# Expert tiles of 256 slots in place of 512 in the two sparse mixture stages

### What does this kernel compute?

```python
x = x + 0.5 * L0_ffn(norm(x)); x = x + L0_attn(norm(x)); x = x + 0.5 * L0_ffn(norm(x))
x = x + 0.5 * L1_ffn(norm(x)); x = x + L1_attn(norm(x)); x = x + 0.5 * L1_ffn(norm(x))

def L1_ffn(xf):                      # xf: 2048 x 128, inner width I = 512, E = 8 experts, K = 2
    logits = relu(xf @ Wr1 + br1) @ Wr2 + br2
    gates = softmax(logits)
    tg, ti = top_k(gates, K)
    tg = softmax(tg / K)
    out = silu(xf @ Ws1 + bs1) @ Ws2 + bs2            # shared expert, all tokens
    for e in range(E):
        h = silu(xf @ We1[e] + be1[e]) @ We2[e] + be2[e]
        out = out + sum(tg * (ti == e))[:, None] * h
    return out
```

### Which lines change?

Tiles hold 256 slots. Each expert keeps one fixed tile; there are 15 overflow tiles, so 23 in all, and four buffers for overflow weights. The ring of gathered rows has four places in place of three and the ring of split inputs three in place of two; the order of the tiles, and of TensorE's turns between the products, is set anew. The shared expert's blocks keep 512 columns.

```diff
 TOP = 2
 STATIC = E
-SPARE = E - 1
-SLOTS1 = 512
+SLOTS1 = 256
+SPARE = TOP * TOK // SLOTS1 - 1
+ROWS1 = SLOTS1 // P
+X_RING = 4
 TABLE = (STATIC + SPARE) * SLOTS1 // P
 UNITS1 = BLOCKS + STATIC + SPARE
 
-TILE_ORDER = [n // 2 + STATIC * (n % 2) for n in range(STATIC + SPARE)]
+TILE_ORDER = [0, 1] + [v for n in range(6) for v in (STATIC + 2 * n, STATIC + 2 * n + 1, 2 + n)] + list(range(STATIC + 12, STATIC + SPARE))
 FIRST_SPARE = BLOCKS + TILE_ORDER.index(STATIC)
...
+def width(w):
+
+    return 512 if w < BLOCKS else SLOTS1
...
-SPARE_RING = 3
+SPARE_RING = 4
...
-        y_t = over("y_turned", "ei", 0, [P, 2, 4, C], F32)
-        x_t = over("x_rows", "ei", 12288, [P, 3, 4, C], F32)
-        xh = over("x_high", "ei", 18432, [P, 2, 512], F32R)
-        xl = over("x_low", "ei", 22528, [P, 2, 512], F32R)
-        y_s = over("y_cols", "ei", 26624, [P, 2, 512], F32)
-        spare_at = [("normed", 0), ("normed", 4 * TOK), ("cmb", 0)]
+        y_t = over("y_turned", "ei", 0, [P, 2, ROWS1, C], F32)
+        x_t = over("x_rows", "ei", 12288, [P, X_RING, ROWS1, C], F32)
+        xh = over("x_high", "ei", 18432, [P, 3, SLOTS1], F32R)
+        xl = over("x_low", "ei", 21504, [P, 3, SLOTS1], F32R)
+        y_s = over("y_cols", "ei", 4096, [P, 2, SLOTS1], F32)
+        spare_at = [("normed", 0), ("normed", 4 * TOK), ("cmb", 0), ("eo", 8192)]
...
                 spare_weights(1)
+                sp.wait_ge(s["logits"], s["pass1"] + 1)
+                spare_weights(3)
                 sp.wait_ge(s["turned"], n1(s, "turned", BLOCKS))
                 spare_weights(2)
...
-                    if v >= 3:
-
-                        pool.wait_ge(s["xt"], n1(s, "xt", v - 2))
-                    for k in range(4):
-                        pool.indirect_dma_start(x_t[:, v % 3, k, :], None, xn_d[:, :],
-                                                bass.IndirectOffsetOnAxis(ap=idx_u[:, 4 * TILE_ORDER[v] + k:4 * TILE_ORDER[v] + k + 1],
-                                                                          axis=0))\
-                            .then_inc(s[f"xg{v % 3}"], 16)
+                    if v >= X_RING:
+
+                        pool.wait_ge(s["xt"], n1(s, "xt", v - X_RING + 1))
+                    for k in range(ROWS1):
+                        at = ROWS1 * TILE_ORDER[v] + k
+                        pool.indirect_dma_start(x_t[:, v % X_RING, k, :], None, xn_d[:, :],
+                                                bass.IndirectOffsetOnAxis(ap=idx_u[:, at:at + 1], axis=0))\
+                            .then_inc(s[f"xg{v % X_RING}"], 16)
...
-                    ins = act.activation(hid_f[:, ring, :], B[c], ACT.Silu, bias=bias(w, c))
+                    n = width(w)
+                    ins = act.activation(hid_f[:, ring, 0:n], B[c][:, 0:n], ACT.Silu, bias=bias(w, c))
                     if w < POOL_UNITS or c + 1 < ICH:
-                        ins = act.activation(hid_h[:, ring, :], B[c], ACT.Silu, bias=bias(w, c))
+                        ins = act.activation(hid_h[:, ring, 0:n], B[c][:, 0:n], ACT.Silu, bias=bias(w, c))
                     ins.then_inc(s["silu"], 1)
...
-                    if w - BLOCKS >= 2:
-
-                        act.wait_ge(s["up"], n1(s, "up", ICH * (w - 1)))
-                    act.activation(xh[:, w % 2, :], B[4], ACT.Copy).then_inc(s["xh"], 1)
+                    if w - BLOCKS >= 3:
+
+                        act.wait_ge(s["up"], n1(s, "up", ICH * (w - 2)))
+                    act.activation(xh[:, w % 3, :], x_turned, ACT.Copy).then_inc(s["xh"], 1)
...
-                        if c == 1 and w + 1 < UNITS1:
-                            inputs(w + 1)
+                        if w == BLOCKS and c == 1:
+                            inputs(BLOCKS + 1)
+                        if c == (3 if w == BLOCKS else 1) and w + 2 < UNITS1:
+                            inputs(w + 2)
...
-                for k in (2, 3):
+                for k in range(2, TOK // SLOTS1):
...
-                lows(BLOCKS, lambda: inputs(BLOCKS + 1))
+                lows(BLOCKS, BLOCKS + 1)
+                inputs(BLOCKS + 2)
                 for w in range(BLOCKS, UNITS1):
                     if w > BLOCKS:
                         expert_out(w - 1)
-
-                    def between():
-                        if w > BLOCKS:
-                            take(w - 1)
-                        if w + 2 < UNITS1:
-                            inputs(w + 2)
-
                     if w + 1 < UNITS1:
-                        lows(w + 1, between)
-                    else:
-                        between()
+                        lows(w + 1, w + 3)
+                    if w > BLOCKS:
+                        take(w - 1)
...
-                    parts(B[c], wh, wl, *x2).then_inc(s["up"], 1)
+                    parts(B[c][:, 0:width(w)], wh, wl, *x2).then_inc(s["up"], 1)
...
-                    for k in range(4):
+                    for k in range(width(w) // P):
...
-                    if c == 1:
-                        turn_in(BLOCKS + 1)
+                    if c % 2:
+                        turn_in(BLOCKS + 1 + c // 2)
                 for w in range(BLOCKS, UNITS1):
                     for c in range(ICH):
                         if w + 1 < UNITS1:
                             up(w + 1, c)
                         down(w, c)
-                        if c == 1 and w + 2 < UNITS1:
-                            turn_in(w + 2)
-                        if c == 1 and w > BLOCKS:
+                        if c == 1 and w + 3 < UNITS1:
+                            turn_in(w + 3)
+                        if c == 3 and w > BLOCKS:
                             turn(w - 1)
```

More of the change, by code:

```diff
@@ L419, in program @@
         F1 = ("xn_out ones_row h1_ps h1 logits shifted ex m ranked oh table idx spare dlt tanh up silu hi rest_s rest down "
-              "sh xg0 xg1 xg2 xt xh xl ys turned taken y_out0 y_out1 sw0 sw1 sw2 yg0 yg1 yg2 yg3 got x")
+              "sh xg0 xg1 xg2 xg3 xt xh xl ys turned taken y_out0 y_out1 sw0 sw1 sw2 sw3 yg0 yg1 yg2 yg3 got x")
         AT = ("v_ps v va a_full a_hi a_free mx_ps mx nm_hi nm nm_dma st exp pv os heads")
@@ L434, in program @@
                     spare=1, dlt=1, tanh=1, up=ICH * UNITS1, silu=ICH * UNITS1, hi=UNITS1 - POOL_UNITS, rest_s=ICH * POOL_UNITS,
-                    rest=ICH * (UNITS1 - POOL_UNITS), down=UNITS1, sh=BLOCKS, xg0=320, xg1=320, xg2=320, xt=15, xh=15, xl=15,
-                    ys=15, turned=UNITS1, taken=UNITS1, y_out0=128, y_out1=112, sw0=192, sw1=128, sw2=128,
+                    rest=ICH * (UNITS1 - POOL_UNITS), down=UNITS1, sh=BLOCKS, xt=STATIC + SPARE, xh=STATIC + SPARE, xl=STATIC + SPARE,
+                    ys=STATIC + SPARE, turned=UNITS1, taken=UNITS1,
+                    y_out0=16 * -(-(STATIC + SPARE) // 2), y_out1=16 * ((STATIC + SPARE) // 2),
                     yg0=128, yg1=128, yg2=128, yg3=128, got=GROUPS1, x=BLOCKS)
+        for r in range(X_RING):
+            PER1[f"xg{r}"] = 16 * ROWS1 * len(range(r, STATIC + SPARE, X_RING))
+        for r in range(SPARE_RING):
+            PER1[f"sw{r}"] = 64 * len(range(r, SPARE, SPARE_RING))
         def n1(s, name, n):
@@ L447, in program @@
         block = ctx.enter_context(nc.Block())
+        x_turned = B[4][:, 0:SLOTS1]
         def head_products(queries, slot, q0, q1):
@@ L1295, in low @@
                         dve.wait_ge(s["hi"], n1(s, "hi", w - POOL_UNITS + 1))
-                    dve.tensor_tensor(hid_l[:, ring, :], hid_f[:, ring, :], hid_h[:, ring, :].bitcast(F32),
+                    n = width(w)
+                    dve.tensor_tensor(hid_l[:, ring, 0:n], hid_f[:, ring, 0:n], hid_h[:, ring, 0:n].bitcast(F32),
                                       ALU.subtract).then_inc(s["rest"], 1)
@@ L1302, in high @@
                     dve.wait_ge(s["silu"], n1(s, "silu", k + 1))
-                    dve.tensor_copy(hid_h[:, k % RING, :], hid_f[:, k % RING, :]).then_inc(s["hi"], 1)
+                    n = width(w)
+                    dve.tensor_copy(hid_h[:, k % RING, 0:n], hid_f[:, k % RING, 0:n]).then_inc(s["hi"], 1)
                 def bias(w):
@@ L1316, in expert_out @@
                         dve.wait_ge(s["spare"], n1(s, "spare", 1))
-                    dve.tensor_scalar(y_s[:, w % 2, :], B[6 + w % 2], bias(w), None, ALU.add).then_inc(s["ys"], 1)
+                    dve.tensor_scalar(y_s[:, w % 2, :], B[6 + w % 2][:, 0:SLOTS1], bias(w), None, ALU.add).then_inc(s["ys"], 1)
                 def take(w):
@@ L1329, in take, with lows @@
                         dve.wait_ge(s[f"y_out{v % 2}"], n1(s, f"y_out{v % 2}", 16 * (v // 2)))
-                    dve.tensor_copy(y_t[:, v % 2, :, :].rearrange("p s c -> p (s c)"), B[5]).then_inc(s["taken"], 1)
+                    dve.tensor_copy(y_t[:, v % 2, :, :].rearrange("p s c -> p (s c)"), B[5][:, 0:SLOTS1]).then_inc(s["taken"], 1)
                 def inputs(w):
                     dve.wait_ge(s["xh"], n1(s, "xh", w - BLOCKS + 1))
```

(21 more changed lines are left out.)

### What does the profiler show before the change?

The page is one execution under the profiler, slowest core; times in us unless marked ns, Lnnn a source line. Parts: engine busy times, 40 slices in busy tenths (PEclk is TensorE's granted clock), DMA queues, the critical chain, the costliest instruction groups (busy, mean ns, idle before and its releaser), DMA issues.

```text
span 1209.8 us, 16596 instructions
## 1 busy us (share of the span) xinstructions
PE 979.7 (81%) x5478; PEld 687.1 (57%) x5478; DVE 756.6 (63%) x1568; ACT 581.1 (48%) x1011; POOL 478.9 (40%) x402
## 2 busy tenths in 40 slices
PE   3899988999999989699988979980488848699920
PEld 3566675555555545466667758870366636578810
DVE  4677746466666652677765567763488854777732
ACT  3566642255555554566655747760221215487700
POOL 2355500100000001355525667607398733776245
PEclk9999988799999985799998879995598867899965
DMA  4022400000000001022221045731011120247522
GB/s 137 1 70 73 146 1 1 1 2 2 2 2 1 1 26 46 0 70 71 70 67 47 1 144 153 149 57 52 22 16 22 18 42 10 90 136 160 94 65 65
DMA packets 97720, 64.51 MB, mean 53 GB/s; under 512 B 39888, under 2 KB 82046, under 8 KB 97662
## 3 DMA queue, kind: packets, MB, share of 16 engines
q1 hardware_dynamic: 91774, 51.70, 14.3%
q0 software_dynamic: 5888, 12.07, 6.6%
HBM read 36.74 MB, written 12.06 MB: 40 GB/s over the span
## 4 chain that ended last, share of the span: by engine, by line
PE 54%; DVE 20%; issue 10%; ACT 7%; POOL 6%; DMA 2%; DVEq 1%; SPq 0%; POOLq 0%
PE banks L1923 6%; PE banks L1611 6%; PE banks L1612 5%; PE banks L1613 5%; DVE normed L1188 5%; ACT hid_high L883 5%; POOL y_rows L769 5%; PE banks L1960 4%; PE banks L2056 3%; PE banks L1888 3%; PE banks L1730 3%; PE banks L1912 2%; PE banks L1948 2%; DVE wide L1197 2%; PE banks L1815 2%
## 5 line engine op out<-in xcount | busy, mean ns | idle before, releaser
L1411 DVE TENSOR_REDUCE mx<-banks 128x1 f32<-128x384 f32 (+3 forms) x256 | 117.7, 488 | 82.7 <-PE banks L1923 81.8
L978 ACT ACTIVATE wide<-banks 128x1024 f32<-128x1024 f32 (+3 forms) x128 | 90.1, 704 | 117.3 <-PE banks L1948 117.0
L756 POOL DMA_INDIRECT x_rows<-xn_d,idx_u x120 | 120.8, 1007 | 56.2 <-issue 31.7
L1191 DVE TENSOR_TENSOR hid_low<-normed,hid_high 120x512 fp32r<-120x512 f32 x96 | 93.1, 970 | 67.0 <-ACT hid_high L883 67.0
L1296 DVE TENSOR_TENSOR hid_low<-hid_full,hid_high 128x512 fp32r<-128x512 f32 x120 | 83.1, 693 | 44.6 <-ACT hid_high L922 39.5
L883 ACT ACTIVATE hid_high<-normed 120x512 fp32r<-120x512 f32 x96 | 60.7, 632 | 89.3 <-DVE normed L1188 89.1
L769 POOL DMA_INDIRECT y_rows<-y_d,pos_u x64 | 60.5, 946 | 82.5 <-DMA y_d<-y_turned 63.6
L1923 PE MATMUL banks<-aarena 32*128 32x384 f32 (+3 forms) x256 | 91.2, 396 | 0.0
L1611 PE MATMUL banks<-ei_high,w_high 128*120 (+1 forms) x192 | 80.6, 420 | 4.7 <-ACT ei_low L841 2.3
L1602 PE MATMUL banks<-consts,normed 128*128 128x128 f32 x96 | 22.1, 404 | 75.0 <-DVE normed L1102 65.4
L920 ACT ACTIVATE hid_full<-banks,be1c 128x512 f32<-128x512 f32 x96 | 67.3, 702 | 26.7 <-PE banks L1613 22.6
(11 more groups left out here) (285 smaller groups left out, 2563.9 us busy)
## 6 DMA issues: line engine op xcount, KB each, us to landing
warena<-in_L_ffn_w_kernel SPq DMA_DIRECT2D x32, 344.0 KB, 3.2
y_d<-y_turned SPq DMA_DIRECT2D x30, 256.0 KB, 3.0
warena<-in_L_ffn_wo_kernel SPq DMA_DIRECT2D x16, 300.0 KB
spare_uh<-u_high SPq DMA_DIRECT2D x14, 256.0 KB, 4.3
spare_ul<-u_low SPq DMA_DIRECT2D x14, 256.0 KB, 4.3
spare_dh<-d_high SPq DMA_DIRECT2D x14, 256.0 KB, 4.6
spare_dl<-d_low SPq DMA_DIRECT2D x14, 256.0 KB, 5.2
u<-in_L_ffn_We SPq DMA_DIRECT2D x1, 2048.0 KB
```

Of the source, the lines that this page charges most:

```text
L756: pool.indirect_dma_start(x_t[:, v % 3, k, :], None, xn_d[:, :], bass.IndirectOffsetOnAxis(ap=idx_u[:, 4 * TILE_ORDER[v] + k:4 * TILE_ORDE ...
L1191: dve.tensor_tensor(hid0_l[0:m, ring, :], hid0_f[0:m, ring, :], hid0_h[0:m, ring, :].bitcast(F32), ALU.subtract).then_inc(mx0["rest"], 1)
L1411: ins = dve.tensor_reduce(mx[:, j % 2, qt, r:r + 1], B[g % 2][:, at:at + P * (qt + 1)], AX, ALU.max)
```

### What were the times without the change?

| what | us |
|---|---|
| time, median of 3 runs | 1207.7 (1206.69 to 1214.43) |
| the profiled execution's own time | 1211.61 |
| its span in the trace | 1209.8 |
| TensorE busy over the span | 979.7 (81%) |
| VectorE, ScalarE, GpSimd busy | 756.6, 581.1, 478.9 |
| stretch 1057 to 1157 (expert tiles of the second sparse stage): TensorE busy | 98.00 of 100 |
| the same stretch: VectorE, ScalarE, GpSimd busy | 74.59, 73.92, 52.23 |
| stretch 1157 to 1209 (results gathered and added): TensorE, GpSimd busy | 0.66, 30.20 of 52 |

### Did it help?

Faster: a run takes 3.7% less time than it did.

The kernel after the change takes 1165.91 us in the median (1161.93 to 1173.74), beside 1213.06 us for the kernel before on the same chip: ratio 0.9629, 95% interval 0.9599 to 0.9659, so about 45 us less (the two medians by themselves lie 47 us apart). The spans of the two profiled executions are 1160.5 and 1209.8 us.

The account below looks back on a forecast made before the run. TensorE was taken to bound the expert-tile loop of both sparse stages. Saving 18 us per stage, 36 in all, less 5 for late DMA bursts, gave 1177 us, range 1160 to 1200.

Parts of the forecast that it names:

- the steady tiles: Sparse-stage tile loop: 15 tiles of 6.45 us (97 us) become 23 of 3.4 us (79 us), 18 us less per stage.
- late transfers: Copies and gathers in the tile loop: bursts that come late take back 2 to 3 us per stage, 5 in all.
- the start: Serial VectorE chain before the loop: seven more overflow experts and four more counts lengthen it by about 1.5 us.
- the ends of the loop and the tail behind it: Tile loop of each sparse stage: its first and last tile are shorter, about 2 us.
- A product over half the columns takes half the time: TensorE in the tile loop: a product goes from 0.232 to 0.125 us, a weight load fitting in about 0.11 us.
- The risk named: Tile loop: products wait 188 ns for weights, 17 us more per stage, kernel near 1240 us; slower by over 1%: 0.07.
- ScalarE and VectorE have room: Tile loop: passes of 383 and 385 ns, eight of each per tile, partly overlapped, take about 2.6 us.
- the sum, 79 us: DMA per stage after the change: overflow weight loads 54 us plus gathers about 25 us, as long as the new loop.

### Why the prediction came out as it did

The main cause of the 45 us is that TensorE streams fewer padded columns. Tokens and experts make 4096 pairs; fifteen tiles of 512 slots are 7680 columns for each product, twenty-three of 256 are 5888. TensorE sets the time of that loop before and after (in the profile it is busy 98.00 of 100 us before, and 10.00 of 10 in the windows after), so the columns are the time. The test that shows it: with seven more narrow tiles per stage, and so the 7680 slots of before, everything else of the change kept and no weight copies added, the kernel took 1212.72 us, 1.0017 of the kernel before, and lost the whole gain. Each of the seven cost 3.3 us. With wide tiles, the new order of the engines' work and the deeper rings the kernel took 1220.15 us, 0.7% more than before: they bring nothing by themselves. In the second stage the loop over the tiles, from its first product to the end of its last, fell from 99.4 to 77.7 us; in the first from 99.5 to 78.5.

The forecast was 1177 us, 31 us less than before, and the kernel gained 45 us, about 14 more. Per stage, the steady tiles gave 20.4 us (15 x 6.42 less 23 x 3.30) and not 18, late transfers took back nothing and not 2.5, and the start grew by nothing to speak of and not by 1.5; the ends of the loop and the tail behind it gave 0.8 us in the first stage and 1.5 in the second, where 2 were forecast. The first three misses each made the gain too small; together the four are about 11 of the 14 us.

Point by point:

- *A product over half the columns takes half the time, and its weight load does not hold it back.* Right. A product came every 0.23 us at 512 columns and every 0.12 at 256, though the load is listed at 188 ns in both. The risk named, products that come only every 188 ns and a kernel of 1240 us, did not come. The listed time of a load is then not its pace. The Trainium skill says, in "TensorE: Matmul & The Clock Gate", under "Step-by-step: what each phase is for", that the weights of the next product load while the current one runs; this trace agrees, with 0.12 us per product, each with a load of its own.
- *A tile takes 3.4 us, so the loop gives 18 us per stage.* The mechanism was right, the size a little low: a tile took 3.30 us, as the forecast kept 0.125 us per product and one came every 0.12, and the tile of before took 6.42 us and not 6.45. The loop of the second stage gave 21.7 us (99.4 to 77.7), about 1.3 of them at its two ends.
- *ScalarE and VectorE have room.* Right in the result, with much less room than thought. The estimate of 383 and 385 ns per pass, from rows of other passes, was low: silu took 489 ns and the subtraction 423 ns. In the loop each was busy about 8.9 of 10 us, so some 2.9 us per tile of 3.30 and not 2.6 of 3.4. That leaves about a tenth.
- *The start of a stage grows by 1.5 us.* Wrong, and small. From the expert counts to the slot table the VectorE chain went from 18.5 to 17.5 us in the second stage and from 16.9 to 17.2 in the first: the four more counts cost 0.17 us each, and the narrower table (46 columns, not 60) won back 0.9 us in its eight passes of 0.65 us, which now take 0.53; the rest goes with single VectorE instructions that took 0.2 us in one stage and 1.2 in another with the same shape. From the table to the first tile's product the time stayed at 11.5 and 11.6 us. The end of the stage, from the last product to the first gather of results, took 4.7 and then 4.4 us.
- *Copies and gathers that come late take back 2 to 3 us per stage.* This is the step that failed. With eleven of fifteen weight copies per stage left out, the two stages took 94.6 and 93.7 us beside 94.7 and 93.8 with them, so the term is nothing and not 5 us. The error was to add the shares of two queues from one window and hold the sum, 79 us, against the loop. The sum itself came to 66 us, since the gathers took 13.6 us and not 25 (one gather took 0.30 us of the engines' time with narrow tiles and 0.53 with wide ones); and engines that are 84 to 91% busy still delivered each copy before TensorE asked for it, without one wait of TensorE for a transfer in the loop.
- *What the sum left out.* It had no term for the fourth weight buffer, and took for granted that weights come in time. That the forecast held without such a term is owed to the change, not to the forecast's reasoning. With three buffers the same narrow tiles took 1198.65 us, ratio 0.9906 and not 0.9629: 33 of the 45 us hang on it. A tile now lasts 3.3 us, a copy needs some 2.5 us to be issued and 4 to land, and behind the write of the tile before it also waited about 2 us. With three buffers and the copy asked for ahead of that write the kernel took 1177.92 us (0.9693). So the reduction in columns is the gain, and the fourth buffer is the condition on which it is kept.

The two stages, from the table of slots to the first gather of results, account for 43.0 us of the 49.3 between the two profiled spans. Of the rest, 2.1 us lie before the first sparse stage's counts, 2.4 in the stretch between the stages, 1.1 after the last stage's first result gather, and 0.7 between counts and tables. The stretch between the stages, which the change leaves as it was, took 209.6 us before and 207.2 after, and 205.4 to 209.1 in the runs of the experiments. The mean granted clock there, 100 to 120 us into the stretch, was 0.84 before and 0.91 after, but it does not tell the lengths apart: it was 0.91 in the run without eleven copies (205.4 us) and also with wide tiles and the new order of the engines' work (209.0 us). What makes the difference is not shown. Nor does what a single execution shows outside the stages have to be in the 45 us, which come from all runs.

### What carries over to other kernels?

When TensorE is without a gap and works on padded tiles, count the padded columns: half as wide a tile cost 3.30 us where the wide one cost 6.42, and seven narrow tiles' worth of padding went. Then ask what the shorter tile does to each prefetch that is counted in tiles: a buffer's life in microseconds halves while the copy's time stays, and one more buffer kept the whole gain here, while the copy ahead of a waiting write in the queue kept 37 of the 45 us. Don't charge for a DMA queue because its share is near one; look for a wait that ends on it.

### What did the runs show of the hardware that was not expected?

- The core's DMA engines, with weight copies within the core for the most part, moved up to 385 GB/s in a slice of 2.3 us of the stage, and at 84 to 91% busy they delayed no product. The Trainium skill gives in "DMA: Bandwidth & Descriptors", under "Specifications", 435 GB/s as the ceiling of the fabric; the trace stays below it.
- The engines' time per gather of 128 rows depended on the tile: 0.53 us in the kernel before, 0.30 after, 0.33 with thirty narrow tiles (16.3% of 120 us for 60), and 0.57 again with wide tiles and the new order of the engines' work (29.3% of 115 us for 59). With narrow tiles and eleven of fifteen weight copies left out it was 0.33 (16.5% of 93 us for 46), so fewer copies beside them do not shorten the gathers. The number of bytes per gather is the same. The cause is not shown by these runs.
- Waits that sum to 12.3 us lengthened a stage by 18.3 us (93.8 to 112.1). TensorE was busy 89.0 us where it was 82.5, for the same 660 or so products, and idle 23.1 us where it was 11.3. So 11.8 of the 18.3 us are idle time, about what the waits sum to, and 6.5 are products that took longer, with a mean granted clock of 0.88 over the stage where it was 0.93 (a mean of the levels 1.2 and 2.4 GHz).
